# Last four experts: four gate buffers loaded ahead, and the last 256 tokens' sums with tokens on the partitions

**Profile.** The page is one execution under the profiler, slowest core; times in us unless marked ns, Lnnn a source line. Parts: engine busy times, 40 slices in busy tenths (PEclk is TensorE's granted clock), DMA queues, the critical chain, the costliest instruction groups (busy, mean ns, idle before and its releaser), DMA issues.

```text
span 295.8 us, 4585 instructions
## 1 busy us (share of the span) xinstructions
PE 278.9 (94%) x1346; PEld 206.3 (70%) x1346; DVE 187.3 (63%) x318; ACT 191.7 (65%) x302; POOL 121.0 (41%) x186
## 2 busy tenths in 40 slices
PE   8598989999998998999999999999999999999985
PEld 6464545555445776788888888888888888888784
DVE  3998976778738796375635635635635635637953
ACT  4477886778784556386576576576576576579710
POOL 3775896556253162262332332332332332332700
PEclk9889999999999999999999999999999999999999
DMA  5920000000002002574444344444444444563103
GB/s 167 246 65 3 0 2 2 0 0 0 0 26 84 0 20 53 163 247 158 143 144 142 142 142 142 135 149 142 141 142 142 142 142 142 166 243 107 38 7 135
DMA packets 16830, 30.05 MB, mean 102 GB/s; under 512 B 2384, under 2 KB 11728, under 8 KB 16688
## 3 DMA queue, kind: packets, MB, share of 16 engines
q1 hardware_dynamic: 16672, 29.69, 30.8%
q10 hardware_dynamic: 144, 0.20, 0.2%
HBM read 28.70 MB, written 1.18 MB: 101 GB/s over the span
## 4 chain that ended last, share of the span: by engine, by line
PE 68%; DVE 15%; issue 5%; ACT 4%; POOL 4%; DMA 2%; ACTq 0%; POOLq 0%; DVEq 0%
PE ps L488 25%; PE ps L515 23%; PE ps L387 5%; PE ps L356 4%; DVE shift L945 3%; PE ps L376 3%; PE ps L525 3%; PE ps L337 1%; ACT probs L647 1%; DMA gate_bc<-gate_scratch 1%; DMA x_all<-x_in 1%; DVE k_pad L1177 1%; DVE probs L1167 1%; POOL q_lo L1314 1%; POOL w_lo L1280 1%
## 5 line engine op out<-in xcount | busy, mean ns | idle before, releaser
L1170 DVE TENSOR_TENSOR act<-probs,gate_bc 128x1024 f32<-128x1024 f32 x28 | 34.8, 1242 | 73.7 <-ACT probs L710 66.1
L1280 POOL TENSOR_TENSOR w_lo<-w_raw,w_hi 128x256 fp32r<-128x256 f32 x32 | 31.7, 991 | 59.4 <-ACT w_hi L688 59.4
L488 PE MATMUL ps<-xT_hi,w_hi 128*128 128x512 f32 x128 | 51.0, 398 | 0.6 <-POOL w_lo L1280 0.6
L1286 POOL TENSOR_TENSOR w_lo<-w_raw,w_hi 128x256 fp32r<-128x256 f32 x34 | 29.8, 878 | 52.3 <-ACT w_hi L697 49.7
L488 PE MATMUL ps<-xT_lo,w_hi 128*128 128x512 f32 x128 | 50.6, 396 | 0.0
L488 PE MATMUL ps<-xT_hi,w_lo 128*128 128x512 f32 x128 | 50.6, 396 | 0.0
L1179 DVE TENSOR_TENSOR act_lo<-act,act_hi 128x1024 fp32r<-128x1024 f32 x29 | 49.5, 1706 | 0.0
L945 DVE TENSOR_REDUCE shift<-ps 128x4 f32<-128x512 f32 x64 | 42.5, 680 | 9.0 <-PE ps L356 8.4
L515 PE MATMUL ps<-act_hi,w_hi 128*128 128x512 f32 x120 | 47.0, 392 | 0.0
L515 PE MATMUL ps<-act_lo,w_hi 128*128 128x512 f32 x120 | 47.0, 392 | 0.0
L515 PE MATMUL ps<-act_hi,w_lo 128*128 128x512 f32 x120 | 46.7, 389 | 0.0
(11 more groups left out here) (146 smaller groups left out, 405.4 us busy)
## 6 DMA issues: line engine op xcount, KB each, us to landing
gate_bc<-gate_scratch SPq DMA_DIRECT2D x30, 512.0 KB, 3.4
w_raw<-w_in SPq DMA_DIRECT2D x68, 128.0 KB, 2.1
v_all<-v_in SPq DMA_DIRECT2D x1, 1024.0 KB, 9.8
krep<-gate_scratch SPq DMA_DIRECT2D x2, 512.0 KB, 4.8
x_all<-x_in SPq DMA_DIRECT2D x1, 768.0 KB, 5.1
out<-x_all SPq DMA_DIRECT2D x3, 256.0 KB, 2.1
krep<-krep_in SPq DMA_DIRECT2D x4, 144.0 KB
x_all<-x_in SPq DMA_DIRECT2D x1, 256.0 KB, 3.2
```

What stands on the lines that cost most here:

```text
L488: last = pe.matmul(ps[:, bank, :], w[:, c, :], xt[:, c, toks], start=k == 0, stop=k == 3 * C - 1)
L1170: dve.tensor_tensor(act[p][:, :], hid[:, slot, :], gates, ALU.mult).then_inc(act_done, 1)
L1280: pool.tensor_tensor(lo[:, :, :], w1_raw[j % 2][:, :, :], hi[:, :, :].bitcast(F32), ALU.subtract) \
```

**Old kernel.**

| | before |
|---|---|
| median time, us | 298.08 |
| profiled execution: time / span, us | 297.59 / 295.8 |
| TensorE busy | 278.9 us (94%) |
| VectorE busy | 187.3 us (63%) |
| ScalarE busy | 191.7 us (65%) |
| GpSimd busy | 121.0 us (41%) |
| mean granted TensorE clock (share of full speed) | 0.994 |
| chain that ended last | PE 68%, DVE 15%, issue 5%, ACT 4%, POOL 4%, DMA 2% |

**Task.**

```python
def step(acc, ew):
    w1, w2, g = ew
    h = jnp.square(jax.nn.relu(xf @ w1.T)) @ w2.T
    return (acc + g[:, None] * h, None)
acc, _ = jax.lax.scan(step, jnp.zeros_like(xf), (W1, W2, gate.T))
...
x = x + _L0_xattn_ref(_layernorm(x, axis=-1), ctx_512, ctx_512)
x = x + _L0_ffn_ref(_layernorm(x, axis=-1), ...)   # shared expert + acc
```

**Change tried.** The gate rows of the last four experts go to four buffers of their own (two in `krep`, as before, and two in `k_parts`), and their loads are issued together ahead of the last weight loads; two loads of the rotating `gate_bc` buffers fall away. The last 256 tokens (blocks 6 and 7) no longer get the last four experts' second layer with features on the partitions and 256 tokens on the free axis (banks 6 and 7, one per feature half); the activations are now the stationary operand and the weights stream, so that the sums arrive with tokens on the partitions, block 6 in bank 6 and block 7 in bank 7. The sums of the earlier experts for these blocks are still turned, in front of that, and are added into x1; the block's sum is added to that. The outputs are stored in parts of 2, 2, 2, 1 and 1 blocks instead of 2, 2, 2 blocks and two halves of 2 blocks.

```diff
--- before.py
+++ after.py
@@ -150,7 +150,8 @@
         ffnT = v_all[:, :, :].rearrange("p (c b) d -> p c (b d)", c=C)
 
         w1_ahead = [q_hi[:, n, :].rearrange("p (c m) -> p c m", c=C) for n in range(4)]
-        gate_last = [krep[:, n * B // 2:(n + 1) * B // 2, :].rearrange("p b d -> p (b d)") for n in range(2)]
+        gate_last = [keys[:, n * B // 2:(n + 1) * B // 2, :].rearrange("p b d -> p (b d)")
+                     for keys in (krep, k_parts) for n in range(2)]
         y = x_all
         w2_last = ((w1_hi[0], w1_lo[0]), (w1_hi[1], w1_lo[1]), (w2_hi[0], w2_lo[0]), (w2_hi[1], w2_lo[1]))
         act_last = [(k_hi[:, n * B // 2:(n + 1) * B // 2, :].rearrange("p b d -> p (b d)"),
@@ -203,7 +204,7 @@
         gateT_ready = [sem(f"gateT_ready{n}") for n in range(2)]
         w1_loaded = [sem(f"w1_loaded{n}") for n in range(2)]
         w2_loaded = [sem(f"w2_loaded{n}") for n in range(2)]
-        gate_last_loaded = [sem(f"gate_last_loaded{n}") for n in range(2)]
+        gate_last_loaded = [sem(f"gate_last_loaded{n}") for n in range(4)]
         gate_bc_loaded = [sem(f"gate_bc_loaded{n}") for n in range(2)]
         w1_hi_ready, w1_ready, w2_hi_ready, w2_ready = (sem("w1_hi_ready"), sem("w1_ready"),
                                                         sem("w2_hi_ready"), sem("w2_ready"))
@@ -211,7 +212,7 @@
         l1_done, relu_done, squared, act_done = sem("l1_done"), sem("relu_done"), sem("squared"), sem("act_done")
         act_hi_ready, act_ready, l2_done = sem("act_hi_ready"), sem("act_ready"), sem("l2_done")
         sums_done = sem("sums_done")
-        first_copied, sums_copied, sums_added = sem("first_copied"), sem("sums_copied"), sem("sums_added")
+        first_copied, sums_copied, block_done = sem("first_copied"), sem("sums_copied"), sem("block_done")
         yT_done, y_ready, y_stored = sem("yT_done"), sem("y_ready"), sem("y_stored")
 
         block = ctx.enter_context(nc.Block())
@@ -221,8 +222,8 @@
         PAIRS_B = (1, FINAL_B)
         STEPS = 4
         FINAL = (ALL - SHARED - AHEAD) // STEPS
-        TURN_BANK = ((4, 4), (5, 5), (0, 0), (2, 4))
-        Y_PARTS = ((0, 0, C), (1, 0, C), (2, 0, C), (3, 0, 1), (3, 1, 1))
+        TURN_BANK = (4, 5, 0, 2)
+        Y_PARTS = ((0, 2), (2, 4), (4, 6), (6, 7), (7, 8))
         LOOP_E = (1, FINAL)
 
         def expert(i, j):
@@ -308,17 +309,15 @@
             with sp.Fori(*LOOP_E) as i:
                 loads(i)
             weights1(FINAL, 3)
-            for n in range(2):
-                sp.dma_start(gate_last[n], gate_dram[EXPERTS - 2 + n].partition_broadcast(P)).then_inc(gate_last_loaded[n], 16)
-            for j in range(STEPS):
-                if j < STEPS - 1:
-                    gates(FINAL, j - 1)
-                weights2(FINAL, j - 1)
-            weights2(FINAL, STEPS - 1)
-            for k, (n, c, w) in enumerate(Y_PARTS):
-                cols = slice(c * P, (c + w) * P)
-                sp.wait_ge(y_ready, k + 1)
-                sp.dma_start(out[:, 2 * n:2 * n + 2, cols], y[:, 2 * n:2 * n + 2, cols]).then_inc(y_stored, 16)
+            for n in range(4):
+                if n == 2:
+                    gates(FINAL, -1)
+                sp.dma_start(gate_last[n], gate_dram[EXPERTS - 4 + n].partition_broadcast(P)).then_inc(gate_last_loaded[n], 16)
+            for j in range(-1, STEPS):
+                weights2(FINAL, j)
+            for n, (first, end) in enumerate(Y_PARTS):
+                sp.wait_ge(y_ready, n + 1)
+                sp.dma_start(out[:, first:end, :], y[:, first:end, :]).then_inc(y_stored, 16)
             sp.wait_ge(y_stored, 16 * len(Y_PARTS))
 
 
@@ -498,7 +497,7 @@
                 for c in cs:
                     for m in range(2):
                         b = 2 * n + m
-                        last = pe.transpose(ps[:, TURN_BANK[n][c], (2 * m + c) * P:(2 * m + c + 1) * P],
+                        last = pe.transpose(ps[:, TURN_BANK[n], (2 * m + c) * P:(2 * m + c + 1) * P],
                                             ffnT[:, c, b * P:(b + 1) * P], ident)
                 last.then_inc(yT_done, 1)
 
@@ -519,13 +518,21 @@
             def last_sums(j, c, first, end):
 
                 (w_hi, w_lo), (a_hi, a_lo) = w2_last[j], act_last[j]
-                third = first > HALF
-                bank, at = (6 + c, 0) if third else (2 * c + first // HALF, first % HALF)
+                bank, at = 2 * c + first // HALF, first % HALF
                 for k, (w, a) in enumerate(((w_hi, a_hi), (w_hi, a_lo), (w_lo, a_hi))):
                     last = pe.matmul(ps[:, bank, at:at + end - first], w[:, c, :], a[:, first:end],
-                                     start=third and j == 0 and k == 0, stop=j == STEPS - 1 and k == 2)
+                                     start=False, stop=j == STEPS - 1 and k == 2)
                 if j == STEPS - 1:
                     last.then_inc(sums_done, 1)
+
+            def token_sums(j, b):
+
+                (w_hi, w_lo), (a_hi, a_lo) = w2_last[j], act_last[j]
+                for k, (w, a) in enumerate(((w_hi, a_hi), (w_hi, a_lo), (w_lo, a_hi))):
+                    last = pe.matmul(ps[:, b, 0:E_DIM], a[:, b * P:(b + 1) * P], w[:, :, :].rearrange("p c m -> p (c m)"),
+                                     start=j == 0 and k == 0, stop=j == STEPS - 1 and k == 2)
+                if j == STEPS - 1:
+                    last.then_inc(block_done, 1)
 
 
             last_b = B - 1
@@ -606,16 +613,13 @@
             for j in range(STEPS):
                 last_sums(j, 1, HALF, HALF + QUARTER)
             for j in range(STEPS):
-                last_sums(j, 0, HALF + QUARTER, T)
-            pe.wait_ge(sums_copied, 3)
-            turn_sums(2, (0, 1))
+                if j == 3:
+                    pe.wait_ge(sums_copied, 3)
+                    turn_sums(3, (0, 1))
+                    turn_sums(2, (0, 1))
+                token_sums(j, 6)
             for j in range(STEPS):
-                if j == 2:
-                    pe.wait_ge(sums_added, 1)
-                    turn_sums(3, (0,))
-                last_sums(j, 1, HALF + QUARTER, T)
-            pe.wait_ge(sums_added, 2)
-            turn_sums(3, (1,))
+                token_sums(j, 7)
 
 
         @block.scalar
@@ -1158,8 +1162,8 @@
 
                 e, p, slot = expert(i, j), j % 2, (SHARED + j) % AHEAD
                 dve.wait_ge(squared, e - SHARED + 1)
-                if isinstance(i, int) and i == FINAL and j >= 2:
-                    gates, loaded, fills = gate_last[j - 2], gate_last_loaded[j - 2], 1
+                if in_last(i, j):
+                    gates, loaded, fills = gate_last[j], gate_last_loaded[j], 1
                 else:
                     gates, loaded, fills = gate_bc[p][:, :], gate_bc_loaded[p], turn(i, j)
                 dve.wait_ge(loaded, 16 * fills)
@@ -1203,20 +1207,19 @@
             activation_lo(FINAL, 3)
             dve.wait_ge(sums_done, 1)
             dve.tensor_copy(ffnT[:, 0, 0:HALF], ps[:, 0, :]).then_inc(first_copied, 1)
-            def add_last(c):
-
-                dve.wait_ge(sums_done, 5 + c)
-                dve.wait_ge(sums_copied, 2 + c)
-                dve.tensor_tensor(ffnT[:, c, HALF + QUARTER:], ps[:, 6 + c, 0:QUARTER], ffnT[:, c, HALF + QUARTER:], ALU.add) \
-                   .then_inc(sums_added, 1)
-
-            for k, (n, c, w) in enumerate(Y_PARTS):
-                if k in (2, 4):
-                    add_last(k // 2 - 1)
-                cols = slice(c * P, (c + w) * P)
-                dve.wait_ge(yT_done, k + 1)
-                dve.tensor_tensor(y[:, 2 * n:2 * n + 2, cols], ps[:, TURN_BANK[n][c], :].rearrange("p (m d) -> p m d", m=2)[:, :, cols],
-                                  x1[:, 2 * n:2 * n + 2, cols], ALU.add).then_inc(y_ready, 1)
+            def add_turned(n, out, turned):
+
+                dve.wait_ge(yT_done, turned)
+                return dve.tensor_tensor(out[:, 2 * n:2 * n + 2, :], ps[:, TURN_BANK[n], :].rearrange("p (m d) -> p m d", m=2),
+                                         x1[:, 2 * n:2 * n + 2, :], ALU.add)
+
+            add_turned(0, y, 1).then_inc(y_ready, 1)
+            add_turned(1, y, 2).then_inc(y_ready, 1)
+            link(add_turned(3, x1, 3))
+            add_turned(2, y, 4).then_inc(y_ready, 1)
+            for n, b in enumerate((6, 7)):
+                dve.wait_ge(block_done, n + 1)
+                dve.tensor_tensor(y[:, b, :], ps[:, b, 0:E_DIM], x1[:, b, :], ALU.add).then_inc(y_ready, 1)
 
 
         @block.gpsimd
```

**Estimate beforehand.** The prediction took TensorE to bound the kernel's end, busy almost without a gap from 262 us on. 298.08 us less 0.6 us (gates) and 0.9 us (end) gave 296.6 us, range 296.0 to 297.5.

**Outcome.** New time over old: 0.9933, so faster.

The changed kernel takes 296.23 us (median of 6 runs, 296.03 to 297.23); the kernel before 298.38 us beside it (6 runs, 297.54 to 299.42). The ratio is 0.9933 with an interval of 0.991 to 0.9955: faster by about 0.7%.

A forecast was written before the change was run, and what follows sets the result against it.

The forecast's parts named there:

- The gate wait: VectorE's 1.02 us idle before the second of the last four gate products goes; gain booked 0.6 us, between 0.4 and 0.9.
- What is given back: 0.5 us taken off the 1.02 us gate wait, as GpSimd's 0.73 us weight remainder now falls into busy VectorE time.
- The end: Behind the last matmul one 0.42 us add remains instead of add, turn, add: 0.95 us saved, 0.9 us booked.
- two more turns ahead of the last matmul: Cost at the kernel's end, 0.1 us or so for the pair, roughly balanced by fewer switches between turns and sums.
- The feared 0.1 us from stores: At the kernel's end the output stores come closer together, which may cost 0.1 us.
- The sum: Whole kernel: 298.08 us less 0.6 us for the gates and 0.9 us for the end, 296.6 us.
- The way to the other side: Back-to-back gate loads delay weights, or GpSimd and VectorE collide; TensorE waits 2 us more, about 298.9 us; slower: chance 0.03.

**Why the prediction held, and where its terms were off.**

The main cause of the gain is two pieces of work and waiting that lay on the last chain and are gone, each worth about 0.8 us in the timed runs. With the four gate buffers alone the kernel took 297.27 us against 298.06 us; with the new end alone 297.28 us; with both 296.40 us against the same 298.06 us.

The prediction said 296.6 us, from 0.6 us for the gates and 0.9 us for the end; 296.23 us was measured. Both mechanisms are shown, each with its part of the change alone. The sizes were less exact than the total: by the first pair of traces the gates were booked 0.08 us too low and the end 0.15 us too high, which partly cancel. The times behind an event below count from VectorE's gate product of the expert ahead of the last four, an operation that both kernels have alike.

- **The gate wait.** The step said that VectorE, idle for 1.02 us until a reused gate buffer was filled, would start its product at once, and that this wait reached TensorE. It did: with the gate buffers alone TensorE started the third of the last four experts 0.99 us earlier, and with only that one gate loaded early into a buffer of its own the kernel came within 0.1 us of that with all four early, in the trace from the same event to the last add.
- **What is given back.** The step took 0.5 us off, because GpSimd's weight remainder would fall into busy VectorE time. That remainder went from 0.73 to 1.67 us, and the VectorE operation behind the two products from 1.22 to 1.77 us; VectorE's last remainder ended 0.45 us earlier instead of about 1.0 us. These two numbers compare with the one trace of before. In the two other traces with the old gate loads the same operation already took 1.76 us, beside GpSimd's next remainder, and a later one was faster. What holds in all of them is the sum: the seven VectorE operations behind the two products took 10.53, 10.59 and 10.60 us with the old gate loads, and 10.97 and 10.98 us in the changed kernel, 0.4 us more, near the 0.5 us taken off. TensorE lost less of it, since only the fourth expert had to wait: of the 0.99 us, 0.68 us was left at the end of the last add. The booked 0.6 us was a little small. The step did not see the second way of the loss: the next weight load waits for that same GpSimd operation and was issued 0.92 us later, and ScalarE then sat idle for 0.79 us. In the changed kernel the two ways meet: VectorE was done with its earlier work and ScalarE with the input of the last product both at 278.76 us, and the product started at 278.80 us. With the GpSimd operation cut to a sixteenth of its elements nothing was won (296.63 us), so removing one way leaves the other, and how the loss divides between them was not shown. The Trainium skill, GPSIMD Engine Reference, section Specifications, says that GpSimd's SBUF interfaces are shared with VectorE, with contention for VectorE instructions that have two SBUF inputs; all operations named here have two, and the trace agrees, with 1.22 against 1.77 us.
- **The end.** The step said that an add and a turn behind the last matmul would go, worth 0.95 us; measured 0.96 us (from the last matmul to the last add 1.27 us before, 0.31 us after). It held two more turns ahead of the last matmul to be balanced by fewer switches between turns and sums. They were not: the last 24 matmuls of the sums, with the turns between them, went from 3.40 us (288.33 to 291.73) to 3.61 us (288.73 to 292.34), 0.21 us more. That is what the two turns cost: the groups of four and of two turns before stretched the matmuls' usual distance of 0.12 us by 0.43 and 0.22 us, the one group of eight by 0.88 us, so 0.11 us for each turn in all three. The pair costs 0.2 us and not 0.1 us, and one group less gave nothing back. The feared 0.1 us from stores that come closer together did not show (2.38 us from the last add to the end of the span before, 2.33 us after). The net was 0.75 us, where 0.9 us was booked.
- **The sum.** 0.68 and 0.75 us make the 1.43 us that the traces show, near the 1.5 us of the prediction. The timed runs showed more, 1.66 us in one comparison and 2.15 us in the other. Part of that is the size of the gate wait, read off one trace: three traces with the old gate loads, two of the kernel before and one of the kernel with the new end alone, had waits of 1.02, 1.21 and 1.46 us, and the prediction was built on the shortest. The second trace of before had 26.82 us from the event to the end of the last add, 1.58 us more than the changed kernel's 25.24 us. The rest, somewhat over half a microsecond in the larger comparison, was not traced; the start of the program varies by about as much between executions of the same kernel (the changed kernel took 296.03 to 297.23 us and the kernel before 297.54 to 299.42 us, and the changed kernel's traced execution ran about 1 us late ahead of all that was changed).
- **The way to the other side** (late weights behind back-to-back gate loads, about 298.9 us; the 2 us named for it on top of 296.6 us would be 298.6 us) came true as a delay but cost nothing: the weight right behind the gates landed 6.6 us after its issue (261.19 us) and not 2.9 us, and it was still 3.2 us ahead of its use. ScalarE's conversion of that weight started 3.20 us behind the event both before and after (269.96 less 266.75 is 3.21 us; 271.03 less 267.83 is 3.20 us). The only weight that an engine waited for was the one held back by GpSimd.

**What to carry to other kernels.**

When the last use of a rotating buffer makes an engine wait for a DMA, look for memory that is dead by then and load it early; one such buffer, for the one load that was waited for, was worth nearly as much as four by the traces (0.58 and 0.68 us). Look first for what the early loads push back: here one weight landed 3.7 us later, and had the slack. An output whose sums arrive already in the layout of the store saves the turn and the second add behind the last matmul, while the part that must still be turned can go in front, at the price of the turns themselves. Ask of each wait that you remove which operation of another engine used that idle time: here GpSimd did, and about a third of the gain was given back (0.99 us at TensorE's start on the third of the last four experts, 0.68 us at the end).

**What the runs showed of the hardware.**

A GpSimd operation of 128 by 16 elements took 1.15 us beside two VectorE operations with two SBUF inputs each, and ended about when they ended (271.57 and 271.48 us); 128 by 256 elements took 0.73 us where VectorE was idle and 1.67 us beside it, and ended 0.61 us behind the pair (273.19 and 272.58 us). The pair of VectorE operations during which GpSimd's began took 2.36 us with either size, no longer than usual. The VectorE operation behind the pair took 1.77 us beside the larger one and 1.24 us behind the small one. So what this operation took beside VectorE came more from where it fell than from its size.

The same 512 KB broadcast load landed 3.3, 3.5 and 3.7 us after its issue in three traces. The four early gate loads of the changed kernel, issued within 2.0 us with a fifth among them, landed 4.4 to 8.6 us after theirs. The Trainium skill, DMA: Bandwidth & Descriptors, section Anatomy of one DMA, fits about 2.0 us and the bytes at 436 GB/s for loads issued by GpSimd, an estimate of 3.2 us for this size; these loads, issued by SyncE, all landed later than that, and no run here has such a load issued by GpSimd.

TensorE's first matmul after a gap is followed at 0.30 to 0.31 us by the next one, where the stream runs at 0.23 us (283.54 to 283.84 us, then 284.07 us, in the changed kernel).
